# Adjacency streamed first, one-hot rows weighted by ScalarE, four feature buffers and transpose mode in a sparse graph network

### What is the reference?

```python
mask = adj > 0
h = x
outs = [h]
for i in range(2):                      # layers 0 and 1 of the kernel
    h = 0.2 * x + 0.8 * _gat_layer(h, mask, W[i], lin_w[i], lin_b[i], attn[i])
    outs.append(h)
x = _layernorm(x + jnp.concatenate(outs, -1) @ mlp_w + mlp_b)

a = (adj == 1).astype(x.dtype)          # layer 2
x1 = a @ x / jnp.sum(a, axis=1, keepdims=True)
x = _layernorm(x + jnp.concatenate([x1, x], 1) @ weight + bias)

# layers 3 and 4: one attention each, the last one with an elu
e = leaky_relu((wh @ a_src)[:, None] + (wh @ a_dst)[None, :])
x = _layernorm(x + softmax(where(adj > 0, e, -big), axis=1) @ wh + bias)
```

### What was edited?

The node loads move behind the first adjacency tile, and the nodes come in a layout that the host arranged, contiguous for each partition; the first products move behind the first fold. The turns (64-wide, float32) and the transposes of one-hot blocks use transpose mode; the latter write bf16 into PSUM, eight to a bank, with a one-column matmul ahead of each batch. In the attention layers 1, 3 and 4 VectorE no longer scales the features: ScalarE writes each float32 one-hot block with the edge weight as its scale, and the sums read the gathered features directly, waiting tile by tile. There are four feature buffers, the two new ones in the space of the adjacency tile, and a buffer is free when the sums have read it. In the drain of a layer the norm of the last group comes ahead of older products, and in layer 1 the last two units of the turns change places.

```diff
-            sp.dma_start(x_turned[0:C, :], xt_in).then_inc(xt_loaded, 16)
-            sp.dma_start(x[:, :, :], x_in.rearrange("(t p) c -> p t c", p=P)).then_inc(x_loaded, 16)
...
             build_load(0, True)
+            sp.dma_start(x_turned[0:C, :], xt_in).then_inc(xt_loaded, 16)
+            sp.dma_start(x[:, :, :].rearrange("p t c -> p (t c)"), x_in).then_inc(x_loaded, 16)
...
+        def feat_of(l, g, f):
+
+            if l == 0:
+                return feat[:, f % 2, 0:form_of(g).chunks, :]
+            if form_of(g) is HEAD:
+                return head_feat[:, f, :, :]
+            return feat[:, f, 0:BODY.chunks, :] if f < 2 else more_feat[:, f - 2, :, :]
...
-                used_in, user = (l, g - 2) if l == 0 or g - 2 >= HEADS else (l - 1, g + NGR - 4)
-                if SLOPE[used_in] is None:
+                if l == 0 or g >= HEADS + 4:
+                    used_in, user = l, g - (2 if l == 0 else 4)
+                elif l == 1:
+                    used_in, user = 0, NGR - 2 + g % 2
+                else:
+                    used_in, user = l - 1, g - 4 + (NGR if g < 4 + HEADS else 0)
+                if used_in == 0:
+                    pool.wait_ge(fs_ready, user + 1)
+                else:
                     pool.wait_ge(sum_mm, used_in * NGR + user + 1)
-                else:
-                    pool.wait_ge(fs_ready, gats_before(used_in) * NGR + user + 1)
...
-                    mm = pe.matmul(ps[0:C, turn_bank(n, path), k * P:(k + 1) * P], stage[:, buffer_of(n, b), k, :], ident[:, :],
-                                   start=True, stop=True)
+                    o, rows = ps[0:C, turn_bank(n, path), k * P:(k + 1) * P], stage[:, buffer_of(n, b), k, :]
+                    mm = pe.transpose(o, rows, ident[:, :]) if k else pe.matmul(o, rows, ident[:, :], start=True, stop=True)
...
-                        for j in range(c * UT, min((c + 1) * UT, form_of(g).npair)):
-                            mm = pe.matmul(ps[:, banks[c % len(banks)], (j - c * UT) * P:(j - c * UT + 1) * P],
-                                           st[:, b, j, :], identb, start=True, stop=True)
+                        pe.matmul(ps[:, banks[c % len(banks)], 0:1], st[:, b, c * BATCH, :], identb[:, 0:1], start=True, stop=True)
+                        for j in range(c * BATCH, min((c + 1) * BATCH, form_of(g).npair)):
+                            mm = pe.transpose(ps[:, banks[c % len(banks)], :].bitcast(BF16)[:, (j - c * BATCH) * P:(j - c * BATCH + 1) * P],
+                                              st[:, b, j, :], identb)
...
+                def weighted_rows(g, b):
+
+                    act.wait_ge(sum_mm, g + l * NGR)
+                    act.wait_ge(edge_exp, g + (gats_before(l) * NGR + 1))
+                    for j, k, e, first, last in form_of(g).in_tiles():
+                        o = act.activation(stf[:, j, :], st[:, b, j, :], ACT.Copy, scale=we[:, e:e + 1])
+                        if last:
+                            o.then_inc(stf_ready, 1)
...
-                        edge_inputs(l, g, b)
-                        scaled(l, g, b)
+                        edge_inputs(l, g, f)
+                        self_weights(l, g)
                     if has(g + 1):
                         places(l, g + 1)
-                    if l < NL - 1 and has(g - VEC_LAG[l]):
+                    if has(g - 1) and not has(g):
+                        post_first(l, g - 1, Sparse, between)
+                    if has(g - 2) and isinstance(g, int) and g == NGR + 1:
+                        post_second(l, g - 2, Sparse, between)
+                    if l < NL - 1 and has(g - VEC_LAG[l]) and not products_first:
                         take_products(AFTER[l][-1], g - VEC_LAG[l], Sparse, True, between)
-                    if has(g - 2):
+                    if has(g - 2) and not (isinstance(g, int) and g == NGR + 1):
                         post_second(l, g - 2, Sparse, between)
-                    if has(g - 1):
+                    if has(g - 1) and has(g):
                         post_first(l, g - 1, Sparse, between)
```

More of the change, by code:

```diff
@@ L23 @@
 UT = 4
+BATCH = 8
 NU = NT // UT
@@ L359, in unit_no, with alternate @@
         def unit_no(n, g):
+            if isinstance(g, int) and (n, g) in SWAPPED:
+                return SWAPPED[n, g]
             return {0: g, 1: g + NGR, 2: g * 2 + 2 * NGR, 3: g * 2 + (2 * NGR + 1)}[n] if n < 4 else g + n * NGR
+        SWAPPED = {(2, NGR - 1): 4 * NGR - 3, (3, NGR - 2): 4 * NGR - 2}
+        def alternate(n, g):
+            return n not in (2, 3) or not (isinstance(g, int) and g == NGR - 1)
         class Sparse:
@@ L396, in pipelined @@
             for g in range(4):
[L397 to L402, removed]
+                turn_of(g, g // 2, g % 4)
+            with eng.Fori(1, NGR // 4 - 1) as i:
+                for f in range(4):
+                    turn_of(4 * i + f, 2 * i + f // 2, f)
+            for g in range(NGR - 4, NGR + lag):
+                turn_of(g, g // 2, g % 4)
         FILLED = 15 + 2 * UT + 1
@@ L573, in gather @@
                     at = chunks_before(g) + e
-                    pool.indirect_dma_start(feat_of(l, g, b)[:, e, :], None, rows,
+                    pool.indirect_dma_start(feat_of(l, g, g % 4)[:, e, :], None, rows,
                                             bass.IndirectOffsetOnAxis(ap=idx[:, at:at + 1], axis=0)).then_inc(gathered[b], 16)
@@ L652, in product @@
                 pe.wait_ge(xt_copied, u + (path.turns + 1))
-                pe.wait_ge(proj_used, u + path.products - (1 if n in (2, 3) else 0))
+                pe.wait_ge(proj_used, u + path.products - (1 if n in (2, 3) and alternate(n, g) else 0))
                 l = LAYER_OF[n]
@@ L796, in own_to_edges, with sums @@
                 mm.then_inc(um_mm, 1)
-            def sums(form, row, edges):
+            def sums(form, row, edges, tile_ready=None):
                 for j, k, e, first, last in form.in_tiles():
+                    if first and tile_ready is not None:
+                        tile_ready(k)
                     mm = pe.matmul(ps[:, 6, k * TC:(k + 1) * TC], row(j), edges(e), start=first, stop=last)
@@ L808, in fold_tile @@
                 def fold_tile(t):
+                    for f in first_of(t - 1):
+                        first_product(f)
                     if t < NT:
                         fold(t, t % 2)
-                    for f in first_of(t - 1):
-                        first_product(f)
+                pe.wait_ge(sparse_const, SPARSE_CONSTS)
+                fold(0, 0)
+                pe.wait_ge(xt_loaded, 16)
                 for f in range(BEFORE_FOLDS):
                     first_product(f)
-                pe.wait_ge(sparse_const, SPARSE_CONSTS)
-                fold(0, 0)
                 for g in range(TURNS):
@@ L862, in turned_rows, with turn_of @@
                             pe.wait_ge(mb_copied, m + (1 - len(banks)))
-                        for j in range(c * UT, min((c + 1) * UT, form_of(g).npair)):
-                            mm = pe.matmul(ps[:, banks[c % len(banks)], (j - c * UT) * P:(j - c * UT + 1) * P],
-                                           st[:, b, j, :], identb, start=True, stop=True)
+                        pe.matmul(ps[:, banks[c % len(banks)], 0:1], st[:, b, c * BATCH, :], identb[:, 0:1], start=True, stop=True)
+                        for j in range(c * BATCH, min((c + 1) * BATCH, form_of(g).npair)):
+                            mm = pe.transpose(ps[:, banks[c % len(banks)], :].bitcast(BF16)[:, (j - c * BATCH) * P:(j - c * BATCH + 1) * P],
+                                              st[:, b, j, :], identb)
                         mm.then_inc(mt_turned, 1)
-                def turn_of(g, i, b):
+                def turn_of(g, i, f):
+                    b = f % 2
+                    last_products = l == 1 and isinstance(g, int) and g >= NGR - 1
+                    if last_products and g == NGR + 1:
+                        turn(2, g - 2, b, Sparse)
+                        product(2, g - 2, b, Sparse)
+                    if last_products and g != NGR:
+                        turn(3, g - 3, 1 - b, Sparse)
+                        product(3, g - 3, 1 - b, Sparse)
                     if gat and has(g):
@@ L872, in turn_of @@
                         slot_values(form_of(g), lambda j: st[:, b, j, :], 4)
-                    if l == 1 and has(g - 3):
+                    early = last_products and g != NGR
+                    if l == 1 and has(g - 3) and not early:
                         turn(3, g - 3, 1 - b, Sparse)
@@ L877, in turn_of @@
                         turned_rows(g, b)
-                    if l < NL - 1 and has(g - 2):
+                    follows = l < NL - 1 and has(g - 2) and not (last_products and g == NGR + 1)
+                    if follows:
                         turn(AFTER[l][0], g - 2, b, Sparse)
+                    if l == 1 and has(g - 3) and not early:
```

(76 more changed lines are left out.)

28 lines of the change are left out of this document (10 added, 18 removed).

### Where does the old version spend its time?

The page is one execution under the profiler, slowest core; times in us unless marked ns, Lnnn a source line. Parts: engine busy times, 40 slices in busy tenths (PEclk is TensorE's granted clock), DMA queues, the critical chain, the costliest instruction groups (busy, mean ns, idle before and its releaser), DMA issues.

```text
span 2359.6 us, 40505 instructions
## 1 busy us (share of the span) xinstructions
PE 1690.9 (72%) x12263; PEld 1410.6 (60%) x12326; DVE 1667.4 (71%) x7071; ACT 959.1 (41%) x1277; POOL 1376.4 (58%) x1420
## 2 busy tenths in 40 slices
PE   4657677776776558888895866765888885776665
PEld 3324454454454558777784856654777775776665
DVE  2568888888888655878875554444777776687776
ACT  4567777777774013333331211111333231333232
POOL 3023443433533666777746777777577775677773
PEclk9778887888787555656655555555555555555555
DMA  9999999999995121222212222222122222122211
GB/s 328 310 381 413 401 398 409 408 395 405 405 405 195 26 33 23 36 33 33 32 24 32 36 36 35 33 35 33 28 34 36 36 33 32 26 35 35 34 31 22
DMA packets 133819, 337.22 MB, mean 143 GB/s; under 512 B 76749, under 2 KB 78797, under 8 KB 100782
## 3 DMA queue, kind: packets, MB, share of 16 engines
q1 hardware_dynamic: 89774, 286.41, 32.2%
q0 software_dynamic: 43840, 48.49, 13.2%
HBM read 321.38 MB, written 13.40 MB: 142 GB/s over the span
## 4 chain that ended last, share of the span: by engine, by line
DMA 27%; PE 26%; issue 16%; DVE 14%; POOL 8%; ACT 6%; DVEq 1%; SPq 1%; ACTq 0%; POOLq 0%
DMA adjq<-adj 23%; PE ps L801 15%; POOL arena L574 8%; PE ps L646 5%; DMA arena<-table,arena 3%; ACT arena L1021 2%; PE ps L864 2%; PE ps L783 2%; PE ps L661 2%; ACT arena L1032 2%; DVE arena L1548 1%; ACT arena L1009 1%; DVE arena L1601 1%; SPq L477 1%; DVE arena L1515 1%
## 5 line engine op out<-in xcount | busy, mean ns | idle before, releaser
L574 POOL DMA_INDIRECT arena<-table,arena x1226 | 1216.8, 993 | 849.8 <-issue 412.5
L801 PE MATMUL ps<-arena 128*128 128x66 f32 x3680 | 736.9, 396 | 165.1 <-DVE arena L1601 86.4
L801 PEld LDWEIGHTS ps<-arena 128*128 128x128 f32 x3680 | 725.7, 308 | 176.3 <-issue 140.5
L1009 ACT ACTIVATE arena<-adjq 128x2048 bf16<-128x2048 int32 x256 | 489.0, 1910 | 209.3 <-DMA adjq<-adj 207.4
L1032 ACT ACTIVATE arena<-arena 128x1408 f32<-128x1408 bf16 (+3 forms) x128 | 189.2, 1479 | 586.1 <-DVE arena L1515 331.0
L1515 DVE TENSOR_SCALAR arena<-arena 128x128 bf16<-128x128 bf16 x1536 | 372.6, 275 | 3.1 <-issue 3.1
L744 PE MATMUL ps<-arena 128*128 128x74 bf16 (+2 forms) x1729 | 303.9, 346 | 15.0 <-issue 14.7
L744 PEld LDWEIGHTS ps<-arena 128*128 128x128 bf16 x1792 | 146.0, 117 | 179.8 <-issue 125.2
L1021 ACT ACTIVATE arena<-ps 128x512 bf16<-128x512 f32 (+1 forms) x300 | 157.6, 577 | 170.9 <-PE ps L864 170.8
L574 POOL DMA_INDIRECT adjq<-table,arena x144 | 141.8, 985 | 98.9 <-DMA table<-tab 56.9
L783 PE MATMUL ps<-arena 128*128 128x48 bf16 x1518 | 70.8, 213 | 167.1 <-DVE arena L1548 166.6
(11 more groups left out here) (192 smaller groups left out, 2008.1 us busy)
## 6 DMA issues: line engine op xcount, KB each, us to landing
adjq<-adj SPq DMA_DIRECT2D x256, 1024.0 KB, 8.8
arena<-table,arena POOLq DMA_INDIRECT x1226
table<-tab SPq DMA_DIRECT2D x80, 138.0 KB, 3.4
adjq<-table,arena POOLq DMA_INDIRECT x144
arena<-x_turned SPq DMA_DIRECT2D x1, 2048.0 KB, 15.1
result<-nodes SPq DMA_DIRECT2D x16, 128.0 KB, 2.0
w<-weights SPq DMA_DIRECT2D x1, 346.8 KB
nodes<-x SPq DMA_DIRECT2D x1, 0.2 KB, 22.7
```

What stands on the lines that cost most here:

```text
L574: pool.indirect_dma_start(feat_of(l, g, b)[:, e, :], None, rows, bass.IndirectOffsetOnAxis(ap=idx[:, at:at + 1], axis=0)).then_inc(gathere ...
L801: mm = pe.matmul(ps[:, 6, k * TC:(k + 1) * TC], row(j), edges(e), start=first, stop=last)
L1009: act.activation(ab[:, b, r * QC:(r + 1) * QC], adjq[:, r, :], ACT.Copy, accum_out=rs[:, bass.ds(t, 1), r]).then_inc(converted, 1)
```

### What were the times without the change?

| | |
|---|---|
| median of 3 runs | 2359.31 us (2358.07 to 2362.01) |
| the profiled execution's own time | 2361.21 us |
| its span in the profile | 2359.6 us |
| TensorE matmul busy | 1690.9 us (72%) |
| VectorE busy | 1667.4 us (71%) |
| ScalarE busy | 959.1 us (41%) |
| GpSimd busy | 1376.4 us (58%) |
| chain that ended last, by engine | DMA 27%, PE 26%, issue 16%, DVE 14%, POOL 8%, ACT 6% |

### Did it help?

New time over old: 0.969, so faster.

The kernel after takes 2286.73 us (2285.26 to 2290.82) where the kernel before takes 2360.66 us in the same comparison: a ratio of 0.969, with a 95% interval of 0.9672 to 0.9707, or 74 us less. The forecast was 2273 us with 2235 to 2318 us as its range.

A forecast was written before the change was run, and what follows sets the result against it. The prediction took GpSimd's row gathers, held up by too few feature buffers, to pace the kernel from about 860 us on. Gains of 22 + 22 + 15 + 18 + 9 = 86 us off 2359 gave 2273 us, range 2235 to 2318 us.

The forecast's parts named there:

- The limit: From about 860 us on, GpSimd's row gathers pace the kernel; waiting for one of two feature buffers holds them up.
- The term for the buffers: Attention layers: four buffers let gathers run ahead, winning 22 us in the second, 22 in the fourth, 15 in the last.
- the condition that a turn be shorter than its 17 gathers: For the buffer gain, the computing turn must stay under 21.4 us, the time of 17 gathers.
- The weighting by ScalarE: In each turn ScalarE weights 23 blocks of 128x128 at 0.3 us, 7 us in all, replacing VectorE's 1.33 us scaling.
- the way to 2420 us: Slower case: a weighted block costs 0.65 us, ScalarE's turn passes 25 us and paces 48 turns; slower had chance 0.06.
- The drain, 18 us: Layer borders: normalizing the last group before older products takes about 5 us out of each; three or four give 18 us.
- the sum of 86 us: All forecast gains together: 22 + 22 + 15 + 18 + 9 us, taken off 2359 us.
- The start: Kernel start: the adjacency stream no longer waits 19.76 us behind node loads, whose move costs some 11; about 9 us won.

### Why was the prediction right, and which terms were off?

**The limit was named rightly.** The prediction said that the gathers of GpSimd pace the layers, that a shortage of feature buffers holds them up, and that more buffers bring them to their own pace. The main cause of the measured 74 us is this, together with the shorter turn of layer 1: four buffers alone, put into the kernel before, gave 36 us (ratio 0.9853), and four buffers with transpose mode gave 59 us (ratio 0.9745). With two buffers in place of four, each held until the sums have read it, the rest of the change is slower than the kernel before (2374.8 us, ratio 1.0082).

**The term for the buffers, 22 + 22 + 15 = 59 us, was mis-sized.** It took the whole difference between 1.338 us and 1.257 us for a gather as a wait for a buffer. The trace of before has 46 us of such waits, mostly three of 11 to 13 us behind the two long first groups of a layer, and four buffers alone won 36 us. Part of the difference is the gathers' own time: before, the 274 of layer 1 were busy for 274.3 us and the 274 of layer 2, the one without attention, for 261.8 us. In layer 1 four buffers alone took away 20.5 us of waits and won 11.5 us, because the gathers ran 5.8 us longer (280.1 us) and the wait for tables behind the layer 1.6 us.

**Transpose mode had no term of its own in the sum and was worth 20 to 34 us.** The prediction counted the fewer passes as something that pays for the weighting. Added to four buffers alone, transpose mode took the kernel from 2320.7 to 2300.6 us. With plain products in its place the changed kernel took 2320.27 us, 34 us more than with it, and its wait for tables behind layer 1 rose from 18.39 to 48.31 us. The prediction had set the condition that a turn be shorter than its 17 gathers, and hadn't asked which part of the change meets it. In layer 1 a turn of the changed kernel took 20.7 us against 21.7 us of its gathers; with plain products it took 23.2 us against 21.9, and the condition failed.

**The weighting by ScalarE costs what was forecast, and pays by another way.** A block was put at 0.3 us and takes 0.297; the way to 2420 us, with 0.65 us for a block, didn't come. With the scaling given back to VectorE the kernel took 2297.5 us and its span was 10.2 us longer. The prediction had the scaling as part of the turn's length, but the turn of layer 1 stayed under the pace of its gathers with the scaling too (21.2 us against 22.3). What got longer is the gathers: those that began during a scaling took up to 1.87 us instead of 0.94, and the gathers of the three attention layers together took 820.1 instead of 804.4 us. The Trainium skill (SBUF — State Buffer, "SBUF: two separate sides") states that VectorE and GpSimd share one pair of ports as an exclusive lock, which a VectorE operation with two inputs in SBUF can hold against a GpSimd operation that reads SBUF. The trace agrees: a gather that began 0.67 us before the end of such a scaling took 0.55 us longer.

**The drain, 18 us, was the wrong step.** The prediction gave about 5 us a border to normalizing the last group ahead of the older products, without a row behind the 5 us. With the old order put back the changed kernel took 2290.16 us, ratio 0.9697 (0.9678 to 0.9716) against 0.969, which can't be told apart. The waits for tables at the borders did fall, from 56.9 to 43.5 us, but they are 46.5 us with the old order (6.60, 23.48, 6.87 and 9.52 us). The border behind layer 1 has two waits in a row, and the reordering moved time from the first to the second.

**That the sum of 86 us came near 74 is in part luck.** The buffers brought 23 us less than their term and the drain hardly any of its 18 us; transpose mode, which had no term, and the gathers that ran shorter without the scaling made up for most of that.

**The start was right.** About 9 us were forecast for the earlier stream; the gathers of layer 0 end at 809.6 instead of 817.7 us, 8.1 us earlier, and in the other traces they end at 806.9 to 809.0 us where the node loads stand behind the first adjacency tile and at 814.4 to 817.7 us where they aren't.

### What carries over to other kernels?

When one engine issues transfers without a break and another consumes them, ask for each layer by itself which period is longer, then give buffers and a shorter turn together. With four buffers and a turn of 23.2 us against 21.9 us of gathers the wait only moved to the next border (48.31 us); with the short turn and two buffers the gathers were held up again (up to 22.81 us). Before work is taken from VectorE for its own sake, look whether its instructions stretch those of GpSimd that run beside them. At a border with two waits in a row, look at both: here an earlier end of the first was given back at the second.

### What did the runs show of the hardware?

TensorE's clock came into it. In a turn of layer 1 after the change the granted clock goes to 1.00 (2.4 GHz) from about 993.3 to 1000.2 us, over the second half of the transposes, the products and the wait for the weights, and back to 0.50 (1.2 GHz) with the sums. The stretches of the kernel after (us, busy times, granted clock before the last two columns):

```profile
992.00:993.00 1.00, 1.00 (x13) 1.00 (x11) 0.99 (x7) 1.00 (x3) 0.69 (x2) 0.50 0.12 20
...
996.00:997.00 1.00, 1.00 (x29) 0.99 (x26) 0.26 (x3) 0.40 (x3) 0.73 (x1) 1.00 0.21 35
...
1002.00:1003.00 1.00, 1.00 (x6) 1.00 (x6) 0.91 (x3) 1.00 (x5) 0.70 (x2) 0.50 0.50 114
```

Without transpose mode the clock of the turn that was looked at was up from about 974.3 to 977.7 us only, so that its products ran at 1.2 GHz: eight of them took 2.10 us, and 1.06 us in the kernel after. From 940 to 1120 us the mean clock was 0.60 without transpose mode and 0.64 with it. What the clock follows wasn't tried apart. The Trainium skill (TensorE: Matmul & The Clock Gate, "Part 4: PE-mode transpose") states that the full clock doesn't engage for transpose mode. Here it was granted after 2.9 us that were nearly all transposes, with plain sums and scores ahead of these, and stayed during the rest of the transposes, so for this mix of instructions the measurement decides.

Part of a wait can hide in a category: the waits for a buffer, up to 12.89 us in one piece, stand as "issue" in the trace. The number of gathers to a stretch gave them away, and the timeline gave their places.
